# A graph layer in split precision: GpSimd's share of a1 in five runs of two tiles instead of ten of one

**Profile.** One profiled execution on the slowest core, in us unless ns is written; L12 is line 12 of the kernel. 1 busy time (PEld: TensorE's weight loads), 2 busy tenths in 40 slices (PEclk: granted clock), 3 DMA queues, 4 the chain that ended last, 5 costly groups with the idle time before them and its releaser, 6 DMA issues.

```text
span 767.9 us, 11722 instructions
## 1 busy us (share of the span) xinstructions
PE 757.9 (99%) x2968; PEld 548.8 (71%) x2968; DVE 738.8 (96%) x763; ACT 730.0 (95%) x634; POOL 691.6 (90%) x476
## 2 busy tenths in 40 slices
PE   8999999999999999999999999999999999999998
PEld 5546777777777777777777777777777777777775
DVE  6989999999999999999999999999999999999997
ACT  4899999999999999999999999999999999999995
POOL 0149999999999999999999999999999999999997
PEclk9999999999999999999999999999999999999999
DMA  8999999999999999999999999999999999999990
GB/s 356 419 417 379 374 381 354 402 382 380 371 357 404 369 388 392 365 394 364 384 390 373 371 365 402 373 379 383 366 384 384 399 370 362 395 353 402 387 377 14
DMA packets 45225, 285.33 MB, mean 372 GB/s; under 512 B 5152, under 2 KB 5152, under 8 KB 12448
## 3 DMA queue, kind: packets, MB, share of 16 engines
q1 hardware_dynamic: 45072, 285.23, 95.5%
q10 hardware_dynamic: 144, 0.00, 0.0%
HBM read 281.02 MB, written 4.19 MB: 371 GB/s over the span
## 4 chain that ended last, share of the span: by engine, by line
PE 92%; DVE 4%; DMA 1%; POOL 1%; issue 1%; SPq 0%; DVEq 0%; POOLq 0%
PE small L377 25%; PE large L358 25%; PE small L368 24%; PE large L351 17%; DMA room<-x_t 1%; DVE stats L492 1%; DVE e_sb L553 1%; DVE h_sb L548 1%; POOL a_sb L300 1%; POOL e_sb L277 0%; DVE square L523 0%; POOL a_sb L286 0%; DVE gap L500 0%; DVE var L511 0%; DVE error L528 0%
## 5 line engine op out<-in xcount | busy, mean ns | idle before, releaser
L300 POOL TENSOR_TENSOR a_sb<-adj_sb,a_sb 128x1024 fp32r<-128x1024 f32 (+1 forms) x276 | 558.3, 2040 | 12.3
L575 DVE SCALAR_TENSOR_TENSOR d_sb<-lead,adj_sb 128x1536 fp32r<-128x1536 f32 x276 | 482.9, 1750 | 1.3 <-PE large L358 0.4
L468 ACT ACTIVATE lead<-adj_sb 128x1536 fp32r<-128x1536 f32 x276 | 396.2, 1435 | 13.5 <-DVE a_sb L583 13.3
L473 ACT ACTIVATE a_sb<-adj_sb 128x1024 fp32r<-128x1024 f32 (+1 forms) x276 | 341.0, 1236 | 0.0
L358 PE MATMUL large<-d_sb,e_sb 128*128 128x512 f32 x828 | 297.8, 468 | 0.0
L377 PE MATMUL small<-a_sb,h_sb 128*128 128x512 f32 x828 | 236.9, 394 | 3.3 <-POOL a_sb L300 0.9
L583 DVE TENSOR_TENSOR a_sb<-adj_sb,lead 128x512 fp32r<-128x512 f32 (+1 forms) x276 | 235.6, 854 | 0.1
L368 PE MATMUL small<-a_sb,h_sb 128*128 128x512 f32 x828 | 234.0, 391 | 0.0
L358 PEld LDWEIGHTS large<-d_sb,e_sb 128*128 128x128 f32 x828 | 155.6, 188 | 96.5 <-issue 73.6
L377 PEld LDWEIGHTS small<-a_sb,h_sb 128*128 128x128 f32 x828 | 152.9, 188 | 46.6 <-issue 12.5
L368 PEld LDWEIGHTS small<-a_sb,h_sb 128*128 128x128 f32 x828 | 155.4, 188 | 34.7
(11 more groups left out here) (30 smaller groups left out, 96.9 us busy)
## 6 DMA issues: line engine op xcount, KB each, us to landing
adj_sb<-adj_t SPq DMA_DIRECT2D x256, 1024.0 KB, 7.3
room<-x_t SPq DMA_DIRECT2D x18, 256.0 KB, 6.9
room<-h_t SPq DMA_DIRECT2D x16, 256.0 KB, 6.2
out_t<-room SPq DMA_DIRECT2D x16, 256.0 KB, 6.7
room<-x_t SPq DMA_DIRECT2D x7, 512.0 KB, 13.4
touch<-adj_t ACTq DMA_DIRECT2D x1, 2.0 KB, 3.1
```

Of the source, the lines that this page charges most:

```text
L300: nc.gpsimd.tensor_tensor(a2_sb[:, c % SLOTS, t0:WIDE, :], adj_of(c, t0), a1_sb[:, c % PARTS, t0:WIDE, :].bitcast(F32), ALU.subtract).then ...
L468: nc.scalar.activation(lead_of(c), adj_of(c), ACT.Copy, scale=BELOW).then_inc(lead_ready, 1)
L473: nc.scalar.activation(a1_sb[:, c % PARTS, t0:WIDE, :], adj_of(c, t0), ACT.Copy, scale=BELOW).then_inc(a1_ready, 1)
L575: nc.vector.scalar_tensor_tensor(d_sb[:, c % SLOTS, 0:WIDE, :], lead_of(c).bitcast(F32), 1.0 + 1.0 / HALF, adj_of(c), ALU.mult, ALU.subtra ...
```

**Old kernel.**

| what | before |
|---|---|
| time, median of 3 runs (lowest to highest) | 769.62 us (768.75 to 770.83) |
| profiled execution, its time / its span | 769.74 us / 767.9 us |
| TensorE busy, whole span / 350 to 450 us | 99% / 99.77 us of 100 |
| VectorE busy, whole span / 350 to 450 us | 96% / 98.32 us of 100 |
| ScalarE busy, whole span / 350 to 450 us | 95% / 97.74 us of 100 |
| GpSimd busy, whole span / 350 to 450 us | 90% / 96.17 us of 100 |
| DMA engines' mean busy share, 350 to 450 us | 0.99, at 381 GB/s |
| TensorE's share of the chain that ended last | 92% |
| granted TensorE clock, share of full speed | 0.999 |

**Computes.**

```python
h = relu(layernorm(x))                       # x: 8192 x 128
out = x + 0.9 * (adj @ h) + 0.1 * h0         # adj: 8192 x 8192, all float32
```

**Change tried.** GpSimd makes two tiles of a1 in each of five runs, where it made one in each of ten. The list of runs in which VectorE takes two tiles of a2 now holds all five of them and run 12. Base is loaded two units earlier and worked on in runs 11 and 12 instead of 13 and 14 (in the first block still in 15 and 16). Six of the ten plain tiles are other tiles, and the runs that they stand ahead of change; run 12 has two of them ahead, run 1 none.

```diff
-PLAIN = (0, 4, 11, 18, 25, 32, 39, 43, 50, 54)
-PLAIN_AHEAD = (1, 1, 0, 1, 0, 1, 0, 1, 0, 1, 0, 1, 1, 0, 1, 1, 0, 0)
+PLAIN = (0, 7, 11, 21, 25, 32, 42, 43, 50, 57)
+PLAIN_AHEAD = (1, 0, 1, 1, 0, 0, 1, 1, 0, 1, 0, 0, 2, 0, 1, 0, 1, 0)
...
-POOLED = (3, 4, 6, 7, 9, 11, 12, 13, 15, 17)
-TWO = (4, 6, 10, 11, 15, 16)
-EARLY_AT = (0, 6, 13, 20, 0, 6, 13, 19)
-EARLY_FREE = (0, 0, 0, 0, 2, 4, 6, 8)
+POOLED = (4, 7, 10, 14, 17)
+TWO = (4, 7, 10, 12, 14, 17)
+EARLY_AT = (0, 6, 13, 20, 0, 7, 13, 20)
+EARLY_FREE = (0, 0, 0, 0, 4, 4, 6, 8)
...
-BASE_AT = (13, 15)
+BASE_AT = (11, 15)
...
-                if u == RING + 4:
+                if u == RING + 2:
                     store(i)
                     load_base(i, group, half)
...
             def leading_part(c):
 
-                nc.gpsimd.tensor_scalar(a1_sb[:, c % PARTS, 0:1, :], adj_of(c, 0, 1), BELOW, 1.0,
+                nc.gpsimd.tensor_scalar(a1_sb[:, c % PARTS, 0:2, :], adj_of(c, 0, 2), BELOW, 1.0,
                                         ALU.mult, ALU.mult).then_inc(a1_pool, 1)
...
                 for t in reversed(range(WIDE)):
-                    if t == 0 and c in POOLED:
+                    if t == 1 and c in POOLED:
                         pe.wait_ge(a1_pool, pooled(i, c) + 1)
...
-                t0 = 1 if c in POOLED else 0
+                t0 = 2 if c in POOLED else 0
                 nc.scalar.activation(a1_sb[:, c % PARTS, t0:WIDE, :], adj_of(c, t0), ACT.Copy,
                                      scale=BELOW).then_inc(a1_ready, 1)
```

More of the change, by code:

```diff
@@ L279, in landed @@
             def landed(i, c):
-                u = first_tile(c) // TILES_U
-                pool.wait_ge(adj_loaded[u % RING], unit_landed(i, u))
+                u0, u1 = first_tile(c) // TILES_U, (first_tile(c) + 1) // TILES_U
+                pool.wait_ge(adj_loaded[u0 % RING], unit_landed(i, u0))
+                if u1 > u0:
+                    pool.wait_ge(adj_loaded[u1 % RING], unit_landed(i, u1))
             def leading_part(c):
-                nc.gpsimd.tensor_scalar(a1_sb[:, c % PARTS, 0:1, :], adj_of(c, 0, 1), BELOW, 1.0,
+                nc.gpsimd.tensor_scalar(a1_sb[:, c % PARTS, 0:2, :], adj_of(c, 0, 2), BELOW, 1.0,
                                         ALU.mult, ALU.mult).then_inc(a1_pool, 1)
```

**Estimate beforehand.** The prediction took TensorE, 99.8% busy from 350 to 450 us, to bound the repeated blocks. Losing its two late starts, 15 x 0.36 = 5.4 us, takes 769.6 to about 764.2 us; forecast 764.4 us, range 762.5 to 769.5.

**After the run.** The edit saved 1.2% of the run time.

The changed kernel takes 760.89 us (median of 4 runs, 760.66 to 761.11); the kernel before, beside it, 770.19 us (768.75 to 770.83). The ratio is 0.9882, 95% interval 0.9865 to 0.9899: faster by 1.2%, 9.3 us between the medians. The spans of the two profiled executions, 767.9 and 759.3 us, differ by 8.6 us; these are what the trace can divide up.

The account below looks back on a forecast made before the run.

Parts of the forecast that it names:

- Both stalls of TensorE go: In each repeated block, the late starts of two trailing products, 0.09 and 0.27 us of TensorE's time, were to vanish.
- 15 x 0.36 = 5.4 us: Removing TensorE's late starts, 0.09 + 0.27 us a block, in 15 blocks takes 769.6 to about 764.2 us.
- GpSimd has fallen behind, because its additional work bunches up ... more important is the spread: Late in a block GpSimd's a1 and base bunch up; spread out, it ends trailing parts about 1 us early.
- Five pairs save GpSimd about 1 us a block: GpSimd's a1: one call of two tiles takes about 1,047 ns instead of two of 620, about 1 us a block.
- The feared stall in run 1: At a block's start, without its plain tile, VectorE may be late: 0.6 us a block, about 773 us; slower by over 0.3%: 0.11.

Follow-up runs that it names:

- run 12: Not a follow-up run: one of a block's 18 runs of three matrix tiles; in the changed kernel two plain tiles stand ahead of it.
- run 13: Not a follow-up run: one of a block's 18 runs of three matrix tiles; with the new a1 alone GpSimd waits 1.45 us for ScalarE's a1 there.
- run 17: Not a follow-up run: the last of a block's 18 runs of three matrix tiles; it took 2.40 us in the kernel before.

**Why the prediction was right in direction and too small.**

The prediction said faster, 764.4 us (762.5 to 769.5); the kernel takes 760.89 us, 9.3 us less than before where 5.2 were forecast.

**Main cause of the gain.** Before, GpSimd set the pace: in a repeated block it waited for nobody, and its calls, laid end to end, took the block's 46.28 us, against 45.8 us of TensorE's products without their late starts. (A block is 512 rows of the result, worked on in 18 runs of three matrix tiles; the first block has only runs 12 to 17, and 15 repeated ones follow. For a run GpSimd makes some tiles of a2, the remainder, and in some runs also part of a1, the leading part; `base` is 0.1 h0 + x, made once a block.) Two things together took it off the path. Five a1 calls of two tiles (1,052 ns each) instead of ten of one (620 ns and a gap each) shortened its sequence by 1.6 us a block. Base in runs 11 and 12 took two calls, of 0.62 and 1.3 us, out of the stretch of GpSimd's work that begins when ScalarE has made a1 of run 13 and ends with the part for the block's last product. The first alone gave 768.84 us and the second alone 780.79 us, against 769.8 before; both together, with the plain tiles as they were, 763.70 us. The other choice of plain tiles on top brings 760.89 us; alone it makes 774.09. Afterwards TensorE has no late product in a repeated block: 45.76 us, the length of its own products.

**Both stalls of TensorE go: right.** In each repeated block the trailing products (the third group of a run) of runs 15 and 17 started late; they are on time in the trace after.

**"15 x 0.36 = 5.4 us": the step that failed, a term mis-sized.** The sum took TensorE as the engine that bounds a block, and its two late starts, 0.36 us, as all that a block can gain. But GpSimd bounded it, and a block gains the difference between its 46.28 us and TensorE's own products, which is larger than the late starts. What stands behind each late product starts late once more, by 0.08 to 0.09 us: in the trace of before 0.78 and 0.77 us pass from the late product (starts 435.33 and 439.80) to the next group, instead of 0.69:

```profile
436.11 0.85 PE L358 MATMUL large<-d_sb,e_sb 128*128 128x512 f32 x3
...
440.57 1.02 PE L351 MATMUL large<-adj_sb,plain_h 128*128 128x512 f32 x2
```

By whole runs (medians), run 15 took 3.07 us, 0.13 more than other runs with one plain tile, and run 17 took 2.40 us, 0.36 more than other runs without: 0.49 us a block. (The 0.36 of the sum was read from one block; by medians the late starts alone are 0.33.) Another 0.04 us comes from the two plain tiles in one run, whose second costs 0.86 where one by itself costs 0.90. That makes 0.52 us a block as measured: 7.3 us from the start of the first repeated block to that of the last, instead of 5.0, and 0.4 in the last. And the sum left the first, short block at nothing: before, it had stalls of 1.05, 0.92 and 0.19 us, after, one of 1.28, and it became 1.0 us shorter. The rest up to the 9.3 us of the medians, 0.7 us, is within the spread of the runs of before (768.75 to 770.83).

**"GpSimd has fallen behind, because its additional work bunches up ... more important is the spread": half wrong.** The prediction took GpSimd's work to be enough for a block but badly spread, in runs 11 to 15. GpSimd was not behind for a while with time to catch up; it had no time to spare anywhere in the block. Choosing other plain tiles, with two of them ahead of run 12, or moving base, with GpSimd's calls unchanged, made the kernel slower (774.09 and 780.79 us), since neither shortens its sequence and both let it wait: 0.25 and 0.8 us a block, and the block grew by 0.3 and 0.7 us. But the saved volume alone isn't the cause either. With the new a1 alone GpSimd's sequence is as short as in the changed kernel, 44.7 us, and the block is still 46.27, because it then waits 1.45 us for ScalarE's a1 of run 13 and has base to do afterwards: the block's last product is late by 0.36 us, VectorE's last addition waits for that product, ScalarE in the next block for VectorE, and GpSimd again for ScalarE, a loop of 46.28 us. The order of the work decides whether the saved time falls on the path. What the prediction saw, and the runs bear out, is that the two work together: putting base back into runs 13 and 14 in the changed kernel gives 770.28 us, the whole gain lost. The direction came out right because the change holds both; by the reason that the prediction gave, the moves alone should have helped, and they did harm.

**"Five pairs save GpSimd about 1 us a block": 1.6 us.** The calls themselves are 0.94 us shorter (ten of 620 ns against five of 1,052), as the prediction had it; the rest comes from the gaps before and behind the five calls spared, some 0.08 us each, which it left out.

**The feared stall in run 1 didn't come.** The prediction's case against itself was that run 1, with no plain tile ahead, would find VectorE late. Run 1 without its plain tile takes 2.05 us, no more than other such runs. VectorE waited less at the block's start, 5.0 us in all instead of 10.6 for the product on which its last addition of a block hangs; that is 0.35 us a block less, which fits a product that is no longer late.

How the pacing engine is found: the Trainium skill ("Perfetto Trace Analysis", section "Identifying the Most-Contended Engine") takes the engine with the highest occupancy, and leaves out TensorE's matmul busy share, which it calls no good measure of how close a kernel is to roofline. The trace here doesn't agree on the three others: before, from 350 to 450 us, VectorE was busy 98.3%, ScalarE 97.7% and GpSimd 96.2%, and GpSimd was the one that never waited. The rest of its time was the gaps between calls. Not the busy share but the missing releasers behind its idle time showed it. How little time GpSimd has to spare even in the changed kernel, about 1 us a block, is seen when two calls of 128x512 a block, 622 ns each, are added to it: 767.14 us instead of 760.89.

**What to carry to other kernels.**

Look for the engine whose idle time no other engine ends, before you size a stall: its calls and the gaps between them are the length of the loop, and moving work about without shortening them gave nothing here, both times that it was tried. Once it is shorter than the next engine, ask which wait its remaining calls stand behind, and get optional work (here base) done ahead of that wait. Size a stall by start-to-start times of whole runs, in all blocks, the first one too, and not by the late start alone.

**What the runs showed that was not expected.**

Three parts of one change gave 774.09, 780.79 and 768.84 us alone and 760.89 together, against 769.8: two of them slow the kernel by themselves, and the single effects (+4.3, +11.0 and -1.0 us) add up to +14.3, not to -9.3. And a late product costs TensorE more than its lateness: in the repeated blocks of six of the traces 102 trailing products started late, by 0.04 to 1.36 us, and the next group came 0.76 to 0.78 us after each of them, however late it was, where in the changed kernel, with none late, it came after 0.68 to 0.70.
